# Two transformer layers with expert routing: first loads reordered, expert tile restaged, work around the seam moved

## The chip, the cores and the metric

The kernel runs on one core of a Trainium2 chip. The metric is device time in microseconds (us) for one execution; a time given for a kernel is the median of several executions. The profile comes from one execution, whose own time stands beside its span.

## The reference

Sixteen sequences `x` of 128 rows by 128 features go through two layers. Each layer is a cross-attention over the sequence's own context (120 rows) and then an expert network with eight experts, of which each row uses two:

```python
x = x + L0_xattn(layernorm(x), ctx)   # 16 heads of 8; a temperature per head from a small MLP over score statistics
x = x + L0_ffn(layernorm(x))          # rms_norm, router, top 2 of 8 experts: down(u * silu(gate)), weighted sum, skip
x = x + L1_xattn(layernorm(x), ctx)   # 8 heads of 128, a window of 64 dilated keys, softmax
x = x + L1_ffn(layernorm(x))          # router, top 2 of 8 small experts: gelu(x W1 + b1) W2 + b2
```

In the first expert network, `up` has 512 outputs (256 of `u`, 256 of `gate`) and `down` maps 256 to 128. All arithmetic of matrices is in 32 bit floats, with a few products split into halves.

## The kernel before, in words

Each engine has its own program, written out by hand: the order of the statements in an engine's block is the order in which that engine works, and `wait_ge(semaphore, value)` is the only tie between engines. `software_pipeline` runs a list of (lag, stage) pairs over the 16 sequences: in step s it calls each stage for sequence s minus its lag. `tile_pipeline` does the same over expert tiles.

Loads are issued from SP's queue (SyncE) and, for `x`, from ACT's. DMAs of one queue stand in the order in which they were issued.

- **The front.** SP issues 13 small loads (constants, the four weights of the first attention, biases, the MLP's weights, the router) on `ld_first`, then contexts 0 and 1, eight small loads, and then seven large loads (`large_loads`, 5.2 MB of expert and second-layer weights) with contexts 2 and 3 between them. PE waits for all 13 of `ld_first` before its first transpose (L1531), and turns and combines the MLP's weights (L1536 to 1546) before the first sequence. DVE computes the layer norm statistics of all 16 sequences (L998 to 1007) ahead of everything else; POOL makes `rstd0` of them.
- **Stage A, the first attention's scores.** Per sequence b: normalise (`a_norm`, DVE), turn x and context (`a_turn`, PE), copy (`a_turned`, ACT), project (`a_project`, PE), expand the keys by head (`a_expand`, POOL), 16 heads of scores in two halves (`a_scores`, PE), row maxima (DVE), 16 exponentials (`a_softmax`, ACT, L644), statistics (DVE). SP loads context b once the turning of b-2 is done (`load_ctx`), and with each context from the fourth on it issues a store of 768 KB of zeros (L461) that clears the rows of `by_expert`.
- **Stage B, the first attention's output**, 16 steps, with the router behind it. The sequences form two parts, of 7 and of 9. At step 13 DVE picks the experts of part 0 (`pick_experts`), PE ranks the rows (`rank`), and at step 14 DVE writes the rows' places (`place_rows`). POOL then scatters the normalised rows into `by_expert` in DRAM, one indirect DMA for a sequence and a choice: 14 for part 0 (`scatter`), two in each step from 15 on and six behind the pipeline. `tile_table` (14 small DVE operations on one partition) computes for each tile of 128 rows its expert and its first row.
- **The seam.** Behind stage B, PE and DVE make the second attention's bias rows (`attention_weights`), DVE picks and PE ranks part 1, and SP may load the first tile once the table of its part and all 14 scatters are there (L500, L501).
- **The tile stage**: 46 tiles, 21 of part 0 and 25 of part 1. Before the change a tile goes: load (SP), `ct_turn` (PE), `ct_turned` (DVE), `ct_up_project` (PE, one product with 512 moving columns, the tile's rows being stationary), `ct_gate` (ACT, silu), `ct_product` (DVE), `ct_turn_hidden` (PE, two transposes), `ct_hidden` (ACT), `ct_down_project` (PE), `ct_result` (DVE), store (SP). SP and PE read a value of the table into a register for every tile (L504, L1762). POOL scatters part 1 meanwhile, one scatter for each turned tile. From tile 28 on, every second tile also combines a sequence of part 0 (`c_combine`, statistics and norm on DVE, a transpose and a small product on PE).
- **Stage D**, second attention and second experts, until the end.

The tile's product before the change, with the expert number in a register:

```python
w = upT[:, bass.ds(tile_expert[n] * UP_TILES, UP_TILES), :].rearrange("p t c -> p (t c)")
nc.tensor.matmul(psum[:, n % 2, :], ct_xT[:, n % 2, :], w, start=True, stop=True).then_inc(ct_up, 1)
```

Of the kernel before, what the change touches and what calls it, by code (L numbers as in the profile page):

```python
# [16 lines left out]
P = 128  # L17
# [42 lines left out]
RING_C = 4  # L60

# [76 lines left out]
def build(nc, cols, t, out):  # L138
    with ExitStack() as ctx:
# [131 lines left out]
        ct_hT, ct_y = c_part(1792, (2, HID0)), c_part(2304, (RING_C, D))  # L271
# [19 lines left out]
        tile_tab = sb("tile_tab", [1, 2, 2, PARTS[1].tiles + 1], U32)  # L291
# [57 lines left out]
        def scored_at(ph, b):  # L349
# [6 lines left out]
        ld_first, ld_w, ld_late, ld_ctx = sem("ld_first"), sem("ld_w"), sem("ld_late"), [sem("ld_ctx0"), sem("ld_ctx1")]  # L356
# [20 lines left out]
        ct_xt, ct_xe, ct_up, ct_si, ct_hm, ct_ht, ct_he, ct_dn, ct_ye = (  # L377
            sem("ct_" + n) for n in ("xt", "xe", "up", "si", "hm", "ht", "he", "dn", "ye"))
# [16 lines left out]
        N_FIRST, N_W, N_LATE = 13, 15, 8 + NB  # L395
        block = ctx.enter_context(nc.Block())


        @block.sync
        def _(sp):  # L400
            first = [
                (cst[:, 0:cols["sel"][1]], t["consts"][:, 0:cols["sel"][1]]),
                (nat0[:, 0, :], t["L0_xattn_Wq"]),
                (nat0[:, 1, :], t["L0_xattn_Wk"]),
                (nat0[:, 2, :], t["L0_xattn_Wv"]),
                (nat0[:, 3, :], t["L0_xattn_Wo"]),
                (bq0, t["L0_xattn_bq"].rearrange("(p c) -> p c", c=1)),
                (bk0, t["L0_xattn_bk"].rearrange("(p c) -> p c", c=1)),
# [7 lines left out]
            assert len(first) == N_FIRST  # L416
            for dst, src in first:
                sp.dma_start(dst, src, allow_slow_non_contiguous=True).then_inc(ld_first, 16)


            def load_ctx(b, z):
                reused(sp, a_tps, b)
                sp.dma_start(craw[:, z, :], t["ctx_1024"][b]).then_inc(ld_ctx[z], 16)

            for b in range(2):
                load_ctx(b, b)
# [21 lines left out]
            for dst, src in small_loads:  # L448
# [8 lines left out]
            sp.wait_ge(k_picked, 1)  # L457
            with sp.Fori(2, NB // 2) as i:
                for z in range(2):
                    load_ctx(i * 2 + z, z)  # L460
                    sp.dma_start(by_expert[bass.ds((i * 2 + z - 4) * CLEAR_ROWS, CLEAR_ROWS), :].rearrange(  # L461
                        "(p a) d -> p a d", p=P), zeros.unsqueeze(1).to_broadcast([P, CLEAR_ROWS // P, D])).then_inc(zeroed, 16)
# [33 lines left out]
            def load_tile(n):  # L496
                h = int(n >= PARTS[1].first_tile)
                i = n - PARTS[h].first_tile
                if i == 0:
                    sp.wait_ge(k_tab, h + 1)  # L500
                    sp.wait_ge(scattered[h], 16 * PARTS[h].slots)  # L501
                if n >= RING_C:
                    sp.wait_ge(ct_xt, n - RING_C + 1)
                row = sp.value_load(tile_tab[0:1, h, 1, i:i + 1], min_val=0, max_val=ROWS - P)  # L504
                tile_rows[n] = row
                sp.dma_start(ct_x[:, n % RING_C, :], by_expert[bass.ds(row, P), :]).then_inc(ld_ct[n % RING_C], 16)
# [81 lines left out]
        TABLE_TILE = 6  # L588
# [20 lines left out]
        def _(act):  # L609
            for g in range(X_GROUPS):  # L610
# [101 lines left out]

            def ct_gate(n):
# [3 lines left out]
            def ct_hidden(n):  # L717
                act.wait_ge(ct_ht, n + 1)
                if n >= 2:
                    act.wait_ge(ct_dn, n - 1)  # L720
                nc.scalar.copy(ct_hT[:, n % 2, :], psum[:, 3, 0:HID0]).then_inc(ct_he, 1)
# [9 lines left out]
            def ct_tail(n):  # L731
                for late, stage in ((4, tail_evict("c")), (6, tail_scores("c"))):
# [4 lines left out]
            tile_pipeline([(1, ct_gate), (2, ct_hidden), (0, ct_halves), (0, ct_tail)])  # L737
# [47 lines left out]
        def _(pool):  # L785
# [13 lines left out]
            for g in range(X_GROUPS):  # L799
                of = slice(4 * g, 4 * g + 4)  # L800
                pool.wait_ge(ln0_ag, g + 1)
                nc.gpsimd.tensor_scalar(rstd0[:, of], mean0[:, of, 1], LN_EPS, None, ALU.add).then_inc(ln0_eps, 1)
                pool.wait_ge(ln0_eps, g + 1)
                nc.gpsimd.tensor_tensor(rstd0[:, of], rstd0[:, of], half_power.to_broadcast([P, 4]), ALU.pow
                                        ).then_inc(ln0_r, 1)

# [6 lines left out]
            def a_keep(b, z):  # L813
                pool.wait_ge(a_q, b + 1)
                nc.gpsimd.tensor_copy(qT[:, b, :], qs[:, z, :]).then_inc(a_qkeep, 1)

# [78 lines left out]
            def b_scatter(b, z):  # L895
                at = b - (ROUTE_B + 2 - 3)
                if 0 <= at and at * 2 < PARTS[0].slots:
                    for i in range(2 * at, 2 * at + 2):
                        scatter(0, i)
# [1065 lines left out]
```

## Time and profile before

| what | value |
|---|---|
| time, median of 3 (lowest to highest) | 505.67 us (505.07 to 506.78) |
| the profiled execution: its time, its span | 507.01 us, 505.2 us |
| PE busy, DVE busy, ACT busy, POOL busy | 83%, 70%, 53%, 40% of the span |
| mean granted TensorE clock | 0.949 of full speed |

Busy time of an engine is a share of the whole span; the stages have different limits, so each is read by itself. PE is TensorE's matmuls, PEld its weight loads, which run beside them; a 32 bit product is recorded as two loads and two matmuls, a transpose as one of each.

### The profile page before, as it was taken

How to read it: one execution, taken by the hardware profiler on the slowest of the kernel's cores; microseconds unless marked ns; L12 is line 12 of the kernel's file. 1: busy time of each engine (PE TensorE's matmuls, PEld its weight loads, DVE VectorE, ACT ScalarE, POOL GpSimd, SP SyncE). 2: the span in 40 equal slices, each digit the busy share in tenths (PEclk: the TensorE clock that was granted, in tenths of full speed). 3: DMA queues.
4: the chain of work that ended last, by engine and by line, in shares of the span. 5: the costliest groups of instructions: out<-in, count | busy, mean ns of one | idle time of the engine just before them, and what ended most of it. 6: DMA issues, size and time to landing. Idle time of an engine off the chain costs nothing.

```text
span 505.2 us, 11805 instructions
## 1 busy us (share of the span) xinstructions
PE 419.7 (83%) x3475; PEld 314.3 (62%) x3475; DVE 351.7 (70%) x1156; ACT 270.1 (53%) x890; POOL 204.3 (40%) x388
## 2 busy tenths in 40 slices
PE   1767777566799978758999899688999999998997
PEld 1423333343467756635566566578898889987787
DVE  5289999985288858535444765589888867787673
ACT  0399999983446624404333333247475575766521
POOL 4333453510044416754472562344646343314410
PEclk9989999959699979869999999989999999999999
DMA  6997466201000000112333331100000000000011
GB/s 138 242 328 213 140 187 173 41 1 33 4 5 6 5 3 19 37 58 85 91 95 84 95 94 54 43 21 12 23 12 11 2 1 1 3 0 2 1 42 43
DMA packets 54593, 30.92 MB, mean 61 GB/s; under 512 B 10237, under 2 KB 52103, under 8 KB 54535
## 3 DMA queue, kind: packets, MB, share of 16 engines
q1 hardware_dynamic: 49830, 24.82, 17.6%
q0 software_dynamic: 2048, 4.20, 2.9%
q10 hardware_dynamic: 2656, 1.18, 0.9%
q8 instruction: 30, 0.49, 0.4%
q14 instruction: 29, 0.23, 0.1%
HBM read 14.45 MB, written 15.73 MB: 60 GB/s over the span
## 4 chain that ended last, share of the span: by engine, by line
PE 53%; ACT 19%; DVE 13%; issue 9%; DMA 2%; SPq 2%; POOL 1%; POOLq 0%; DVEq 0%; ACTq 0%
PE psum L1773 8%; PE psum L1529 7%; ACT wa L644 7%; PE psum L1714 7%; ACT work L750 5%; PE psum L1811 5%; PE psum L1831 4%; PE psum L1820 3%; PE psum L1697 3%; PE psum L1790 3%; PE psum L1852 2%; PE psum L1899 2%; ACT work L769 2%; DVE scored L1065 2%; PE psum L1864 1%
## 5 line engine op out<-in xcount | busy, mean ns | idle before, releaser
L644 ACT ACTIVATE wa<-psum,negmax 128x120 f32<-128x120 f32 x256 | 68.2, 442 | 2.1 <-DVE negmax L1052 2.1
L750 ACT ACTIVATE work<-work,d 128x120 f32<-128x120 f32 x128 | 48.7, 384 | 13.2 <-DVE d L1454 13.2
L715 ACT ACTIVATE c_area<-psum 128x256 f32<-128x256 f32 x46 | 17.6, 383 | 67.8 <-PE psum L1773 67.8
L1773 PE MATMUL psum<-upT,c_area 128*128 x92 | 52.4, 652 | 0.0
L680 ACT ACTIVATE work<-psum 120x1024 f32<-120x1024 f32 x32 | 31.0, 1021 | 31.2 <-PE psum L1702 31.2
L1393 DVE TENSOR_TENSOR c_area<-psum,c_area 128x256 f32<-128x256 f32 x46 | 19.5, 423 | 40.4 <-ACT c_area L715 40.4
L1582 PE MATMUL psum<-wa 64*128 64x480 f32 x128 | 37.6, 670 | 11.6 <-issue 8.5
L824 POOL TENSOR_TENSOR wa<-kT,cst 128x960 f32<-128x960 f32 x16 | 28.6, 1788 | 45.4 <-ACT kT L623 45.4
L1065 DVE BATCH_NORM_STATS2 scored<-wa 128x6 f32<-128x240 f32 x128 | 43.3, 401 | 3.9 <-issue 2.9
L1529 PEld LDWEIGHTS psum<-cst,c_area 128*128 128x128 f32 x154 | 22.8, 149 | 35.3 <-issue 25.3
L1529 PE MATMUL psum<-cst,c_area 128*128 128x128 f32 x154 | 36.2, 286 | 7.2 <-DVE c_area L1387 4.3
L1052 DVE TENSOR_REDUCE negmax<-psum 128x8 f32<-128x960 f32 x32 | 36.7, 1146 | 6.6 <-PE psum L1582 6.6
L886 POOL DMA_INDIRECT by_expert<-scored,rows_at x32 | 31.3, 978 | 24.6 <-PE psum L1529 20.7
L941 POOL DMA_INDIRECT c_area<-by_expert,rows_at x32 | 31.8, 992 | 22.6 <-DMA by_expert<-c_area 15.1
L1820 PE MATMUL psum<-ctxT,work 128*128 128x120 f32 x256 | 33.3, 285 | 5.9 <-DVE work L1430 5.9
L1820 PEld LDWEIGHTS psum<-ctxT,work 128*128 128x128 f32 x256 | 31.5, 200 | 6.4 <-DVE work L1430 6.4
L1852 PEld LDWEIGHTS psum<-work 120*128 120x128 f32 x256 | 30.9, 191 | 2.9 <-issue 1.5
L1811 PE MATMUL psum<-xT,qk 128*128 128x128 f32 x256 | 32.1, 279 | 0.0
L1852 PE MATMUL psum<-work 120*128 120x128 f32 x256 | 31.3, 275 | 0.9 <-ACT xnT L698 0.9
L848 POOL TENSOR_TENSOR rstd<-mv,eps 128x1 f32<-128x1 f32 x16 | 3.3, 204 | 69.7 <-DVE mv L1178 69.7
L1529 PE MATMUL psum<-cst,work 128*120 128x128 f32 (+1 forms) x184 | 26.5, 293 | 5.4 <-issue 4.2
L1439 DVE TENSOR_TENSOR work<-psum,cst 128x480 f32<-128x480 f32 x32 | 19.5, 651 | 15.5 <-PE psum L1820 15.5
(280 smaller groups left out, 1075.0 us busy)
## 6 DMA issues: line engine op xcount, KB each, us to landing
by_expert<-work SPq DMA_DIRECT2D x12, 768.0 KB, 4.7
c_area<-by_expert SPq DMA_DIRECT2D x46, 64.0 KB, 1.9
by_expert<-c_area SPq DMA_DIRECT2D x46, 64.0 KB, 1.6
x<-in_x_dram ACTq DMA_DIRECT2D x4, 256.0 KB, 5.4
work<-in_L_ffn_w_down_dram SPq DMA_DIRECT2D x1, 1024.0 KB
wa<-mscratch SPq DMA_DIRECT2D x64, 2.0 KB
out_dram<-wa SPq DMA_DIRECT2D x8, 128.0 KB, 1.8
wa<-in_ctx_dram SPq DMA_DIRECT2D x16, 60.0 KB, 1.9
```

What stands on the lines that cost most here:

```text
L644: e = nc.scalar.activation(prob[:, z, head, :], psum[:, score_bank(b, half) + h // 4, (h % 4) * LK:(h % 4 + 1) * LK], ACT.Exp, bias=negmax ...
L750: e = nc.scalar.activation(e1[:, z, h, :], s1[:, z, h, :], ACT.Exp, bias=d8[:, z, 3, h:h + 1], accum_out=d8[:, z, 4, h:h + 1])
L941: nc.gpsimd.indirect_dma_start(y_rows[:, r, j, :], None, by_expert[:, :], bass.IndirectOffsetOnAxis(rows_at[:, h, i:i + 1], 0)).then_inc(l ...
L1052: nc.vector.tensor_reduce(negmax[:, z, :].rearrange("p (a c h) -> p a c h", a=2, c=2)[:, :, half], banks(score_bank(b, half), 2)[:, :, 0:4 ...
L1065: s = nc.vector.bn_stats(bnout[:, bass.ds(b * HALF0 + h // 2, 1), :].rearrange("p a s -> p (a s)"), prob[:, z, h:h + 2, :].rearrange("p h ...
L1529: return nc.tensor.transpose(dst, src, ident[0:k, 0:k])
L1582: m = nc.tensor.matmul(psum[:, score_bank(b, half) + g, 0:4 * LK], qs[rows, z, :], kexp[rows, z, 4 * half:4 * half + 4].rearrange("p i k - ...
L1714: m = nc.tensor.matmul(psum[32 * g:32 * g + 32, 4, c * LQ:(c + 1) * LQ], w, probT[:, z, 4 * g + i, :], start=(i == 0), stop=(i == 3))
L1773: nc.tensor.matmul(psum[:, n % 2, :], ct_xT[:, n % 2, :], w, start=True, stop=True).then_inc(ct_up, 1)
L1811: m = nc.tensor.matmul(psum[:, h // 4, (h % 4) * LQ:(h % 4 + 1) * LQ], qk1[:, h, :], xT[:, b, :], start=True, stop=True)
L1820: m = nc.tensor.matmul(psum[:, 2 + h // 4, (h % 4) * LK:(h % 4 + 1) * LK], q2[:, z, h, :], ctxT[:, b, :], start=True, stop=True)
L1852: m = nc.tensor.matmul(dst, a1T[:, z, h, :], vw[:, z, h, :], start=(h == 0), stop=(h == H1 - 1))
```

## The change

The front: `ld_first` shrinks to eight loads, five on SP (the identity and four weights) and three on ACT's queue behind the first quarter of `x`; six further loads get `ld_mlp`, behind contexts 0 and 1. ACT runs one exponential before it issues the other three quarters of `x`. Statistics are made for the first four sequences, the others behind the second `a_norm`; the MLP's turning and weights move into the steps of sequences 0 to 2. Contexts 2 to 5 are issued ahead of the large loads, which follow contexts 4 and 5 in two lots, each with a store of zeros behind it.

The tile: four products of 128 moving columns with the expert's weights stationary, so that the result comes out turned; the two transposes and `ct_hidden` go. ACT copies the tile's expert weights (128 by 512) into `ct_w` and takes over `ct_result`. Registers are read for four tiles at a time (`read_four`), now on ACT too. The seam: `tile_table` in five pieces, part 0's behind stage B, part 1's over tiles 4 to 8; the bias copies, `rank(1)` and `place_rows(1)` go into tiles 0 to 3; scatters start at step 14 with up to four in a step. Combining: sum in one tile, statistics in the next.

```diff
-        N_FIRST, N_W, N_LATE = 13, 15, 8 + NB
+        N_FIRST, N_MLP, N_W, N_LATE = 8, 6, 15, 8 + NB
...
+        def read_four(eng, column, n, top):
+            h = int(n >= PARTS[1].first_tile)
+            i = n - PARTS[h].first_tile
+            if i % 4:
+                return {}
+            if i == 0:
+                eng.wait_ge(k_tab, h + 1)
+            _, values = nc.values_load_multi_w_load_instructions(tile_tab[0:1, h, column, i:min(i + 4, PARTS[h].tiles)],
+                                                                 engines=[eng.engine], min_val=0, max_val=top,
+                                                                 skip_runtime_bounds_check_because=BOUNDED)
+            return {n + j: value for j, value in enumerate(values)}
...
+            for dst, src in (
+                    (ident, t["consts"][:, slice(*cols["ident"])]),
+                    (nat0[:, 0, :], t["L0_xattn_Wq"]),
+                    (nat0[:, 1, :], t["L0_xattn_Wk"]),
+                    (nat0[:, 2, :], t["L0_xattn_Wv"]),
+                    (nat0[:, 3, :], t["L0_xattn_Wo"])):
+                sp.dma_start(dst, src).then_inc(ld_first, 16)
...
+            load_ctx(2, 0)
+            for dst, src in small_loads[:4]:
                 sp.dma_start(dst, src, allow_slow_non_contiguous=True).then_inc(ld_w, 16)
-            for b in range(2, 4):
-                for dst, src in large_loads[2 * (b - 2):2 * (b - 1)]:
+            load_ctx(3, 1)
+            for dst, src in small_loads[4:]:
+                sp.dma_start(dst, src, allow_slow_non_contiguous=True).then_inc(ld_w, 16)
+            sp.wait_ge(k_picked, 1)
+            for b, of in ((4, large_loads[0:3]), (5, large_loads[3:])):
+                load_ctx(b, b % 2)
+                for dst, src in of:
                     sp.dma_start(dst, src).then_inc(ld_w, 16)
-                load_ctx(b, b % 2)
-            for dst, src in large_loads[4:]:
-                sp.dma_start(dst, src).then_inc(ld_w, 16)
+                clear(b)
...
-        TABLE_TILE = 6
+        TABLE_PIECES = 5
+        SCATTERS = {ROUTE_B + 1: range(2), ROUTE_B + 2: range(2, 5), ROUTE_B + 3: range(5, 9), ROUTE_B + 4: range(9, 11),
+                    ROUTE_B + 5: range(11, PARTS[0].slots)}
...
+            load_x(0)
+            rest = slice(cols["ident"][1], cols["sel"][1])
+            for dst, src in ((bq0, t["L0_xattn_bq"].rearrange("(p c) -> p c", c=1)),
+                             (bk0, t["L0_xattn_bk"].rearrange("(p c) -> p c", c=1)),
+                             (cst[:, rest], t["consts"][:, rest])):
+                act.dma_start(dst, src, allow_slow_non_contiguous=True).then_inc(ld_first, 16)
+            act.wait_ge(k_exp, 1)
+            nc.scalar.activation(small[:, 7, 0:1], euler[:, 0:1], ACT.Exp)
+            for g in range(1, X_GROUPS):
+                load_x(g)
...
+            def ct_weights(n):
+                staged.update(read_four(act, 0, n, NE - 1))
+                e = staged.pop(n)
+                if n >= 2:
+                    act.wait_ge(ct_up, n - 1)
+                nc.scalar.copy(ct_w[:, n % 2, :], upT[:, bass.ds(e * UP_TILES, UP_TILES), :].rearrange("p t c -> p (t c)")
+                               ).then_inc(ct_we, 1)
...
-            tile_pipeline([(1, ct_gate), (2, ct_hidden), (0, ct_halves), (0, ct_tail)])
+            tile_pipeline([(0, lambda n: ct_weights(n) if n < TILES else None), (1, ct_gate), (2, ct_result), (0, ct_halves), (0, ct_tail)])
...
+            x_stats(0)
             dve.wait_ge(w0_ps, 1)
             nc.vector.tensor_copy(w4T[:, :, :], psum[:, 0, :].rearrange("p (i d) -> p i d", i=4)).then_inc(w0_sb, 1)
...
             def a_norm(b, z):
-                if isinstance(b, int) and b == 1:
+                if b == 2:
+                    dve.wait_ge(w0_ps, 2)
+                    nc.vector.tensor_copy(w1T[:, :], psum[0:3, 4, 8:8 + DH0]).then_inc(w0_sb, 1)
...
+                if b == 1:
+                    for g in range(1, X_GROUPS):
+                        x_stats(g)
...
+            nc.vector.tensor_tensor(bqk[:, :], bqk1[:, 0], bqk1[:, 1], ALU.mult).then_inc(l1_dve, 1)
+            for piece in range(TABLE_PIECES):
+                tile_table(0, piece)
             pick_experts(1)
-            place_rows(1)
...
             def ct_route(n):
-                if n == TABLE_TILE:
-                    tile_table(1)
+                if n == 0:
+                    dve.wait_ge(l1_pe, L1_SUMS)
...
+                elif n == 1:
+                    place_rows(1)
...
+                elif n - 4 in range(TABLE_PIECES):
+                    tile_table(1, n - 4)
...
+            def c_parts(n):
+                for late, stages in ((0, (c_combine,)), (1, (c_stats, c_aggr)), (3, (c_norm,))):
...
-            tile_pipeline([(0, lambda n: ct_turned(n) if n < TILES else None), (1, ct_product), (3, ct_result), (0, ct_route),
-                           (0, lambda n: c_tail(lambda late: c_step(n, late), 2))])
+            tile_pipeline([(0, lambda n: ct_turned(n) if n < TILES else None), (1, ct_product), (0, ct_route),
+                           (0, c_parts)])
...
+                if b == 1:
+                    mlp_turns()
...
                                  ).then_inc(a_qkv, 1)
+                if b == 1:
+                    mlp_weights()
...
             def ct_up_project(n):
                 pe.wait_ge(ct_xe, n + 1)
+                pe.wait_ge(ct_we, n + 1)
...
-                w = upT[:, bass.ds(tile_expert[n] * UP_TILES, UP_TILES), :].rearrange("p t c -> p (t c)")
-                nc.tensor.matmul(psum[:, n % 2, :], ct_xT[:, n % 2, :], w, start=True, stop=True).then_inc(ct_up, 1)
-
-            def ct_turn_hidden(n):
-                pe.wait_ge(ct_hm, n + 1)
-                if n:
-                    pe.wait_ge(ct_he, n)
-                for j in range(DN_TILES):
-                    m = turn(psum[:, 3, j * P:(j + 1) * P], ct_h[:, n % 2, j * P:(j + 1) * P], P)
-                m.then_inc(ct_ht, 1)
+                for j in range(UP_TILES):
+                    m = nc.tensor.matmul(psum[:, n % 2, j * P:(j + 1) * P], ct_w[:, n % 2, j * P:(j + 1) * P], ct_xT[:, n % 2, :], start=True, stop=True)
+                m.then_inc(ct_up, 1)
...
+            tile_pipeline([(0, lambda n: ct_turn(n) if n < TILES else None), (0, ct_route), (1, ct_up_project), (2, ct_down_project),
+                           (0, lambda n: c_part(c_logits, c_step(n, 6))),
+                           (0, lambda n: c_part(c_turn, c_step(n, 4)))])
```

## Rows read from the trace of the kernel before

**Rows 1.** Busy time by engine in one stretch, stage A.

```profile
25.00:108.00 83.00, 55.75 (x266) 27.31 (x262) 76.82 (x199) 80.47 (x340) 33.66 (x58) 0.93 0.57 166
```

**Rows 2.** Timeline of the front: start, length, engine, line, operation; idle time before it.

```profile
2.61 0.43 SPq L418 DMA_DIRECT2D nat<-in_L_xattn_Wo_dram  x1
5.10 0.87 DVE L1002 BATCH_NORM_STATS2 wa<-x 128x6 f32<-128x128 f32 x4 [3.04 <-DMA x<-in_x_dram]
6.80 1.05 POOL L804 TENSOR_TENSOR rstd<-rstd,eps 128x4 f32<-128x4 f32 x1
9.83 1.31 PE L1529 MATMUL psum<-cst,nat 128*128 128x128 f32 x5 [9.83 <-DMA nat<-in_L_ffn_w_router_dram]
10.98 0.69 DVE L1010 COPY w4T<-psum 128x512 f32<-128x512 f32 x1 [0.77 <-PE psum L1529]
14.86 0.47 PE L1529 MATMUL psum<-cst,xn 128*128 128x128 f32 x1
15.61 1.28 ACT L632 ACT_TABLE_LOAD   x1 [15.61 <-PE psum L1529]
25.05 4.12 ACT L644 ACTIVATE wa<-psum,negmax 128x120 f32<-128x120 f32 x16 [0.23 <-DVE negmax L1052]
```

**Rows 3.** Timeline of ACT, the exponentials of two sequences of stage A.

```profile
57.42 4.27 ACT L644 ACTIVATE wa<-psum,negmax 128x120 f32<-128x120 f32 x16
...
98.38 4.44 ACT L644 ACTIVATE wa<-psum,negmax 128x120 f32<-128x120 f32 x16
```

**Rows 4.** Busy time in a short stretch; its last column is the DMA rate, GB/s.

```profile
30.00:32.00 2.00, 1.20 (x10) 0.93 (x10) 2.00 (x5) 2.00 (x10) 2.00 (x3) 1.00 1.16 323
```

**Rows 5.** DMA issues of the page: count, KB each, us to landing.

```profile
by_expert<-work SPq DMA_DIRECT2D x12, 768.0 KB, 4.7
```

**Rows 6.** Timeline of DVE and POOL around the first scatter.

```profile
190.88 0.18 DVE L1244 CAST rows_at<-small 128x14 uint32<-128x14 f32 x1
...
195.84 1.25 POOL L886 DMA_INDIRECT by_expert<-scored,rows_at  x1 [0.20 <-issue]
```

**Rows 7.** The chain of waits over the seam: start, length, what.

```profile
217.96 2.23 DMA by_expert<-scored,rows_at
...
222.42 1.87 DMA c_area<-by_expert
...
224.81 1.71 PE psum L1773 x2
```

**Rows 8.** The chain of waits over seven tiles of part 0 and 1.

```profile
264.53 0.96 PE psum L1773 x2
265.49 0.22 PE psum L1529 x2
265.71 0.45 PE psum L1790 x4
...
277.28 1.00 PE psum L1773 x2
```

**Rows 9.** The chain of waits, tiles with combining, eight tiles apart.

```profile
290.29 1.13 PE psum L1773 x2
...
307.33 1.06 PE psum L1773 x2
```

**Rows 10.** Timeline of PE: first products of stage D, eight of 128 columns.

```profile
318.90 1.95 PE L1811 MATMUL psum<-xT,qk 128*128 128x128 f32 x16
```

**Rows 11.** Instructions of one line, with ns least, median, most.

```profile
L1811 PEld LDWEIGHTS psum<-xT,qk x256: 192/192/333, 318.8 to 442.7; 128*128 128x128 f32 x128
```

**Rows 12.** The same for PE's register read, one for each tile.

```profile
L1762 PEldq TENSOR_LOAD <-tile_tab x46: 297/302/487, 220.0 to 311.8; - x46
```

**Rows 13.** Groups of ACT instructions in the tile stage: busy, mean ns, idle before.

```profile
L715 ACT ACTIVATE c_area<-psum 128x256 f32<-128x256 f32 x46 | 17.6, 383 | 67.8 <-PE psum L1773 67.8
L698 ACT COPY work<-psum 128x128 f32<-128x128 f32 x7 | 2.0, 284 | 0.0
L728 ACT CAST w_hi<-ew 128x512 fp32r<-128x512 f32 x1 | 0.6, 630 | 0.0
```

More of the change, by code:

```diff
@@ L60 @@
 RING_C = 4
+BOUNDED = ("an expert is the smaller of NE - 1 and a sum of ones; a tile's first row lies in its expert's region, which "
+           "holds every tile that the same table counts")
 def part_of(b):
@@ L415, in _ @@
             ]
[L416 to L426, printed above, removed]
+            assert len(mlp_loads) == N_MLP
+            for dst, src in mlp_loads:
+                sp.dma_start(dst, src, allow_slow_non_contiguous=True).then_inc(ld_mlp, 16)
             small_loads = [
@@ L731, in ct_tail @@
             def ct_tail(n):
-                for late, stage in ((4, tail_evict("c")), (6, tail_scores("c"))):
+                for late, stage in ((5, tail_evict("c")), (7, tail_scores("c"))):
                     b = c_step(n, late)
@@ L895, in b_scatter @@
             def b_scatter(b, z):
[L896 to L899, printed above, removed]
+                for i in SCATTERS.get(b + 3, ()):
+                    scatter(0, i)
             software_pipeline(pool, [(0, b_stage), (3, tail_rstd("b")), (3, b_scatter)], peel=NB)
-            for i in range(2 * (NB - (ROUTE_B + 2 - 3)), PARTS[0].slots):
-                scatter(0, i)
             weight_exp(0)
@@ L996, in _, with x_stats @@
             i.then_inc(consts_set, 1)
-            bn0 = wa[:, 0:NB * 6].rearrange("p (b s) -> p b s", b=NB)
-            for g in range(X_GROUPS):
+            bn0 = small[:, 0, 0:NB * 6].rearrange("p (b s) -> p b s", b=NB)
+            def x_stats(g):
                 dve.wait_ge(ld_x[g], 16)
@@ L1421, in c_tail @@
                             stage(b, b % 2)
-            tile_pipeline([(0, lambda n: ct_turned(n) if n < TILES else None), (1, ct_product), (3, ct_result), (0, ct_route),
-                           (0, lambda n: c_tail(lambda late: c_step(n, late), 2))])
+            def c_parts(n):
+                for late, stages in ((0, (c_combine,)), (1, (c_stats, c_aggr)), (3, (c_norm,))):
+                    b = c_step(n, late)
+                    if b is not None:
+                        for stage in stages:
+                            stage(b, b % 2)
+            tile_pipeline([(0, lambda n: ct_turned(n) if n < TILES else None), (1, ct_product), (0, ct_route),
+                           (0, c_parts)])
             def d_queries(b, z):
@@ L1551, in a_turn @@
                 pe.wait_ge(ld_ctx[z], (b - z + 2) * 8)
-                if not isinstance(b, int) or b >= 1:
+                if b == 0:
+                    pe.wait_ge(w0_sb, 1)
+                else:
                     pe.wait_ge(a_xc, b)
+                if b == 1:
+                    mlp_turns()
                 h = b - (NB - H1)
@@ L1577, in run @@
                     pe.wait_ge(a_kexp, b + 1)
+                    if b == 0 and half == 1:
+                        pe.wait_ge(w0_sb, 7)
                     if 2 * b + half >= SCORE_RING:
```

228 lines of the change are left out of this document (109 added, 119 removed).

## The prediction

> **What bounds the kernel now.** I read the busy times by stretch first, to see which engine each stage leans on, then the timeline or the chain of waits inside the stages that the change touches.
>
> The front is a chain, not a busy engine. PE stands still until 9.83, released by the router's load, the last of the thirteen of `ld_first` [rows 2]. It then spends 10.98 to 14.86 on the MLP's weights and reaches the first sequence's turning at 14.86; ACT adds a table load of 1.28 in front of its first copy, and the first exponentials start at 25.05 [rows 2]. From there ACT sets the pace of stage A: it is busy for 80.5 of 83.0 us [rows 1], and the sequences follow each other every (98.38 - 57.42) / 8 = 5.12 us [rows 3]. So an earlier first exponential moves the whole of stage A by as much, as long as the contexts arrive. Between 25.05 and 57.42 lie six sequences and 32.37 us, 1.65 more than 6 x 5.12: that much was lost to late data.
>
> The seam is a chain through POOL: the last scatter of part 0 is issued at 217.96 and lands 2.23 later, the first tile lands 1.87 after 222.42, and the first up product starts at 224.81 [rows 7].
>
> In the tile stage PE is the bound. In the chain of waits there is almost nothing but its products: up 0.96, two transposes 0.22, down 0.45 [rows 8], and seven tiles from 264.53 to 277.28 give 1.82 a tile, which leaves 0.19 for the turning and the handing over. With combining, eight tiles take 307.33 - 290.29 = 17.04, or 2.13 a tile [rows 9]. From the first up product (224.81) to stage D's first product (318.90) it is 94.1 us [rows 7, 10].
>
> **The front, part by part.** `ld_first` now holds five loads on SP, whose fifth is issued by 3.04 [rows 2], and three on ACT's queue behind a quarter of x. That quarter was used at 5.10 among all the other loads [rows 2]. The last of the eight cannot land before 3.04 + 1.87 = 4.9 (the landing of rows 7), and hardly after 6.5, the 5.10 with some 0.2 MB of constants and a landing behind it. I take 5.8. Then as before 1.15 to PE's four transposes being out (9.83 to 10.98), 0.69 for DVE's copy [rows 2], 0.4 for the normalising: turning at 8.1, where it was 14.86. The statistics don't hold it: `rstd0` was ready 2.75 after x arrived (5.10 to 6.80 + 1.05) [rows 2], so about 7.
>
> From the turning to the exponentials it was 25.05 - 14.86 = 10.19. ACT's table load (1.28) goes, since the warming exponential loads it while ACT waits. The MLP's 3.88 of work comes back: its turning stands ahead of sequence 1's, its products (`mlp_weights`) behind sequence 1's projection and so ahead of sequence 0's scores. They wait for a DVE copy that stands behind the statistics of twelve sequences, three groups of 1.25 (0.87 + 0.38), which wait for three quarters of x that ACT issues only after its table load, by about 6. I expect them done by 12 and PE there at 14, so that this wait costs nothing; if x were 3 us later, all scores would be. Some 0.7 of the 3.88 falls into PE's waits for ACT's copies, so 3.2 count. 10.19 - 1.28 + 3.2 = 12.1, first exponentials at 20.2, **4.85 earlier**.
>
> Then the contexts. Contexts 2 to 4 go ahead of the large loads and are safe. Context 6 stands on SP's queue behind 5.24 MB of large loads, two stores of 768 KB of zeros [rows 5], the constants and two contexts: 7.2 MB, issued from about 19. The rate with everything in flight was 323 GB/s [rows 4], so 22 us: it lands at 41.5. Sequence 6's turning stands in PE's order between the two halves of sequence 4's scores, due about 1 us before 20.2 + 4 x 5.12 = 40.7. Late by some 2 to 3, I take 2.5; the kernel before lost 1.65 there, so 0.85 is given back. **Front: -4.0**, between 0 (all of it lost to late contexts) and -7 (MLP hidden, no stall).
>
> **The seam.** The places of part 0's rows are known at 191.06, and the first scatter came at 195.84 [rows 6]; now POOL may start in that step, 4.2 earlier. The train of 14 took 22.1 with three of POOL's small `rstd` groups in it [rows 6, 7]; now it has four and a copy, but less idling: I take 0.6 more. These groups wait behind up to four scatters, so the norms of sequences 14 and 15 come later; DVE's order behind them (`tile_table`, about 3.6 long, then `pick_experts`) still ends before the last scatter has landed, and on PE and ACT only the drain of stage B waits with them. So tile 0 loads 3.6 earlier. `rank(1)` on PE, about 1.5, now lies between tile 0's turning and the first up product. **Seam: -2.1**, between 0 and -4.2.
>
> **The tile.** PE loses two transposes (0.22) and changes one product of 512 columns for four of 128 with their own weights. Stage D has eight such products in 1.95 including the tail [rows 10], so four are 0.90 to 0.97; I take 0.92. 0.19 + 0.92 + 0.45 = 1.56 a tile. Below that lies 1.46, with the gaps closed; above, 1.82, if something else keeps the pace. PE reads registers for four tiles at once; a read is 0.30 [rows 12], and whether one instruction or four are issued the trace of before cannot tell.
>
> ACT takes over: the copy of weights, bounded by 0.63 for a cast of the same size [rows 13], the silu 0.38, the result 0.28 [rows 13]. 1.29 in 1.56 fits. Its order is weights of tile n, silu of n-1, result of n-2. `ct_weights` waits for the product two tiles back, which is done when ACT gets there; behind it waits only a silu, which has a tile's length of slack before down needs its product. `ct_result`, now on ACT, may wait for a store four tiles old (landed long before), with the next weights behind it. POOL's 18 scatters of part 1 need a turned tile each and take about 1.3, less than a tile.
>
> With combining, DVE's chain in a tile halves and loses `ct_result`, so the extra falls from 0.31 to what PE itself does for it, one transpose and one small product in two tiles: 0.20, between 0 and 0.31. 1.76 a tile.
>
> Sum: 27 x 1.56 = 42.1; 18 x 1.76 = 31.7; about 1.5 because the first three tiles run at the lower level of PE's clock, 1.2 GHz, after a seam in which PE mostly waited (an up product took 1.71 there against 0.96 [rows 7, 8]); 0.5 for the table's pieces; 2.5 for the last tile's silu, product and down. 78.3 against 94.1: **-15.8**. Bounds: 1.46 and 1.60 give 72.7 (-21.4), 1.82 and 2.13 give 92.0 (-2.1). Stage D only shifts.
>
> **Together** -4.0 - 2.1 - 15.8 = -21.9 on the profiled execution's 507.0 (span 505.2 and 1.8 around it): 485.1. That execution lies 1.3 above the median, so 483.8.
>
> **Rivals.** *ACT becomes the tile's bound.* If the register reads stand in its path (0.30 each, four for four tiles) it has 1.6 a tile, with two small copies for the combining and some 0.2 of handing over 1.8 to 2.0. 27 x 1.8 + 18 x 2.0 + 4.5 = 89.1, so -5.0 in place of -15.8: 494.6. For it: ACT's work grows from two short instructions to three longer ones. Against: it idled 67.8 us in these tiles [rows 13] and nothing it does is due within the tile. 17 in 100.
>
> *The contexts take the front back.* The zeros and large loads drain slower than 323 GB/s, or context 5 is late as well: no gain before stage B, 487.8. For: all of that traffic now falls into stage A's first sequences instead of ahead of them. 12 in 100.
>
> *Weight loads bind PE: slower.* Four products need eight loads of 0.192 [rows 11], 1.54; if they don't hide behind such short products, up takes 1.54 + 0.85 = 2.4, the tile 3.0, and the stage 27 x 3.0 + 18 x 3.2 + 4.5 = 143, which is 49 more than before: 507 + 49 - 6.1 = 550 on the profiled execution, 549 on the median. It decides from a mean tile of (94.1 + 6.1 - 4.5) / 45 = 2.13 on. Against: sixteen loads of 0.192 are 3.1 us, and in stage D they fit with their eight products into 1.95 [rows 10], so there they do hide. 3 in 100. The Trainium skill's page "TensorE: Matmul & The Clock Gate" (section "Back-to-back issue gap") states about 81 ns for a product of 128 columns against 131 for one of 512 in a stream with weight loads. By that ratio, 4 x 81 / 131 = 2.5, this up product would grow from 0.96 to an estimated 2.4, the same place; rows 8 and 10 (0.96 against half of 1.95) disagree with it for these 32 bit products, and the measurement decides.
>
> *More than forecast*: 1.46 and 1.6 a tile, and contexts in time: 476. 11 in 100.
>
> **Numbers.** The forecast, 478 to 490, has the remaining 57 in 100. The range of 8 in 10 takes in the ACT rival and the better case: 474 to 497. This kernel's measurement can tell about 0.3%, 1.5 us, from no change. Only the weight rival is slower (0.03); no change would need the tile at its upper bound and the front and seam lost at once (0.01); faster 0.96.
>
> **What would show it.** Front: PE's first transpose near 5.8, exponentials near 20; ACT idle near sequence 4. Seam: first scatter near 191, scatter and load times 3 to 4 earlier relative to stage B's end. Tile: up in eight loads and products, 1.56 from tile to tile in the chain of waits, PE's products in it; ACT's copy or register reads there instead would mean the first rival. Wrong above all if the chain in the tiles goes through ACT, or if stage A starts early and ends where it did.

## The result, and the profile after

The changed kernel takes 486.2 us (median of 9 runs, 484.2 to 490.4) against 505.7 (10 runs, 504.8 to 506.8): a ratio of 0.962 with a 95% interval of 0.959 to 0.965. Forecast were 483.8, in a range of 474 to 497. The profiled execution took 486.6 with a span of 484.8, where the kernel before had 505.2: 20.4 less, with 21.9 forecast. All times and ratios are of fast runs; one slow run, 496.7 us at a granted clock of 0.893, of the experiment with contexts 5 and 6 on ACT's queue, is left out. The sum is close, but its terms are not: the front missed by 6.6, and the other three by 1.5 to 2.1 the other way. In parts, by the profile:

| stretch | before | after | change | forecast |
|---|---|---|---|---|
| start to the end of stage A (ACT's table load) | 108.22 | 110.85 | +2.6 | -4.0 |
| from there to the first up product | 116.6 | 113.0 | -3.6 | -2.1 |
| tile stage, to the first product of stage D | 94.1 | 76.2 | -17.9 | -15.8 |
| stage D | 186.3 | 184.8 | -1.5 | 0 |

**The front** starts earlier, as meant, and ends later. The timeline of ACT and PE of the changed kernel (start, length, engine, line, operation, idle before it):

```profile
2.76 1.28 ACT L643 ACT_TABLE_LOAD   x1 [2.76 <-issue]
...
7.16 1.11 PE L1575 MATMUL psum<-cst,nat 128*128 128x128 f32 x4 [7.16 <-DMA nat<-in_L_xattn_Wo_dram]
...
9.32 0.47 PE L1575 MATMUL psum<-cst,xn 128*128 128x128 f32 x1 [1.04 <-DVE xn L1084]
...
21.59 2.12 ACT L676 ACTIVATE wa<-psum,negmax 128x120 f32<-128x120 f32 x8 [0.23 <-DVE negmax L1096]
...
59.88 2.38 ACT L676 ACTIVATE wa<-psum,negmax 128x120 f32<-128x120 f32 x8
...
110.85 1.28 ACT L687 ACT_TABLE_LOAD   x1
```

The row of the kernel before that answers to the last one:

```profile
108.22 1.28 ACT L655 ACT_TABLE_LOAD   x1
```

The transposes of W start at 7.16 (9.83 before), the first sequence is turned at 9.32 (14.86), the first exponentials start at 21.59 (25.05) [rows 2]. But sequence 6, at 59.88, is 2.5 behind the 57.42 of [rows 3]. Between the two lie 38.29 us, 7.6 more than six times 5.12; before it was 1.65 more. PE's timeline shows where: it stands 2.95 ahead of the turning of sequence 5 and 5.17 ahead of that of sequence 6.

```profile
38.05 0.30 PE L1575 MATMUL psum<-cst,xn 128*128 128x128 f32 x1 [2.95 <-issue]
...
48.09 0.44 PE L1575 MATMUL psum<-cst,xn 128*128 128x128 f32 x1 [5.17 <-issue]
```

The only thing that a turning needs and that comes so late is its context. SP's own timeline shows those of sequences 4, 5 and 6 (`wa`) among the large loads and the zeros. An issue that takes microseconds is one in which SP was held up:

```profile
21.05 0.35 SPq L429 DMA_DIRECT2D wa<-in_ctx_dram  x1
21.69 2.74 SPq L479 DMA_DIRECT2D work<-in_L_ffn_w_up_dram  x2
24.48 3.91 SPq L479 DMA_DIRECT2D work<-in_L_ffn_w_down_dram  x1
28.44 2.35 SPq L432 DMA_DIRECT2D by_expert<-work  x1
30.84 3.46 SPq L429 DMA_DIRECT2D wa<-in_ctx_dram  x1
...
40.06 2.96 SPq L481 DMA_DIRECT2D work<-in_consts_dram  x1
43.40 0.37 SPq L429 DMA_DIRECT2D wa<-in_ctx_dram  x1
```

The first of the large loads in the kernel before:

```profile
13.28 2.83 SPq L452 DMA_DIRECT2D work<-in_L_ffn_w_up_dram  x2
```

The rate at which these bytes moved in the changed kernel (last column, GB/s):

```profile
24.00:48.10 24.10, 13.20 (x55) 6.07 (x54) 19.04 (x52) 18.64 (x79) 9.31 (x15) 0.87 1.08 324
```

**The seam.** Chain of waits from the weights of the next layer (L1699) to the first up product (L1828), and POOL's first and last scatter:

```profile
218.43 3.50 PE psum L1699 x16
221.94 0.41 PE psum L1575
...
223.55 0.26 PE psum L1575
223.81 0.89 PE psum L1828 x8
```

```profile
194.81 1.25 POOL L932 DMA_INDIRECT by_expert<-scored,rows_at  x1 [0.20 <-issue]
...
217.25 0.96 POOL L932 DMA_INDIRECT by_expert<-scored,rows_at  x1 [0.30 <-issue]
```

Against [rows 6, 7] the first scatter is 1.0 earlier, though stage A ended 2.6 later: 3.7 within stage B. The train takes 22.4 (22.1 before). From the last scatter's issue to the first up product it is 6.6, where it was 6.9. PE turns tiles 0 and 1 before the first up product; in the kernel before it stood ahead of each of the two for its load:

```profile
223.05 0.47 PE L1529 MATMUL psum<-cst,c_area 128*128 128x128 f32 x1 [1.52 <-DMA c_area<-by_expert]
224.34 0.47 PE L1529 MATMUL psum<-cst,c_area 128*128 128x128 f32 x1 [0.81 <-DMA c_area<-by_expert]
```

So the load at 222.42 in [rows 7] is that of tile 1, and tile 0 was turned 5.1 after the last scatter's issue; now it is 4.7. The chain no longer comes from the scatter but from stage B's last norm and PE's weights behind it.

**The tiles.** A plain tile in the chain of waits (L1828 up, L1839 down, L1575 turning):

```profile
255.25 0.89 PE psum L1828 x8
256.15 0.45 PE psum L1839 x4
256.60 0.11 PE psum L1575
256.70 0.89 PE psum L1828 x8
```

1.45 from up to up, where [rows 8] had 1.82, and nothing between the products. Up is four products with their own weights in 0.89. ACT makes PE stand once, 1.34 at tile 5. It then worked off three casts, in front of the weights of that tile (L752), which in the kernel before lay beside PE's work:

```profile
230.04 1.05 ACT L768 CAST vo_hi<-vo 128x1024 fp32r<-128x1024 f32 x1
230.98 0.62 ACT L770 CAST w_hi<-ew 128x512 fp32r<-128x512 f32 x1
231.50 0.62 ACT L771 CAST rows_r<-wa 128x512 fp32r<-128x512 f32 x1
232.02 0.62 ACT L752 COPY work<-upT 128x512 f32 x1
```

In the tiles with combining the chain goes once through POOL, as POOL issues a gather (L983) only behind a small `rstd` group that waits for DVE:

```profile
283.49 0.19 DVE work L1212
...
284.03 0.56 POOL work L896
...
285.02 1.04 POOL c_area L983
...
286.37 2.67 DMA c_area<-by_expert,rows_at
...
289.06 0.36 DVE x L1446
```

Fifteen of them from 269.11 to 295.43 make 1.75 a tile; [rows 9] had 2.13.

**Stage D** is the same work. Its first 20 us ran at a granted clock of 1.00 (2.4 GHz) here, and at 0.91 on average before (the column in front of the last two; the first line is the changed kernel's):

```profile
300.00:320.00 20.00, 14.17 (x116) 13.47 (x117) 14.89 (x35) 7.33 (x33) 10.74 (x17) 1.00 0.12 30
```

```profile
318.90:338.90 20.00, 14.14 (x107) 13.57 (x106) 13.82 (x34) 6.27 (x32) 9.97 (x14) 0.91 0.13 34
```

### The profile page after: what moved, and what is told of

Same layout as the page of the kernel before. It is cut to its first block, busy times and chain, and to the rows that moved or that the text cites. A ratio compares the mean times of both kernels' runs of the same rounds, so it can differ in the third digit from the quotient of the medians.

```text
span 484.8 us, 11833 instructions
## 1 busy us (share of the span) xinstructions
PE 405.2 (84%) x3659; PEld 328.1 (68%) x3659; DVE 342.4 (71%) x1110; ACT 294.9 (61%) x937; POOL 203.3 (42%) x384
## 4 chain that ended last, share of the span: by engine, by line
PE 54%; ACT 19%; issue 9%; DVE 9%; POOL 4%; DMA 2%; SPq 1%; POOLq 0%; DVEq 0%; ACTq 0%
PE psum L1828 8%; ACT wa L676 8%; PE psum L1575 6%; ACT work L792 6%; PE psum L1774 6%; PE psum L1865 5%; PE psum L1885 4%; PE psum L1839 4%; PE psum L1874 3%; PE psum L1757 3%; POOL by_expert L932 2%; PE psum L1906 2%; PE psum L1953 2%; PE psum L1640 2%; ACT work L811 2%
## 5 line engine op out<-in xcount | busy, mean ns | idle before, releaser
L1828 PE MATMUL psum<-c_area,work 128*128 128x128 f32 x368 | 49.4, 277 | 1.3 <-issue 1.3
L1640 PE MATMUL psum<-wa 64*128 64x480 f32 x128 | 39.3, 698 | 10.9 <-issue 7.7
L1828 PEld LDWEIGHTS psum<-c_area,work 128*128 128x128 f32 x368 | 44.7, 192 | 1.6 <-issue 1.5
L983 POOL DMA_INDIRECT c_area<-by_expert,rows_at x32 | 31.7, 992 | 13.3 <-issue 7.5
L1874 PE MATMUL psum<-ctxT,work 128*128 128x120 f32 x256 | 31.7, 277 | 5.8 <-DVE work L1476 5.8
L1874 PEld LDWEIGHTS psum<-ctxT,work 128*128 128x128 f32 x256 | 30.0, 192 | 6.4 <-DVE work L1476 6.4
L1575 PE MATMUL psum<-cst,work 128*120 128x128 f32 (+1 forms) x184 | 26.5, 293 | 5.4 <-issue 4.2
L752 ACT COPY work<-upT 128x512 f32 x46 | 28.6, 623 | 3.6 <-issue 2.3
L785 ACT COPY work<-psum 120x1024 f32<-120x1024 f32 x16 | 16.2, 1012 | 23.6 <-PE psum L1885 23.5
L1865 PEld LDWEIGHTS psum<-xT,qk 128*128 128x128 f32 x256 | 29.9, 192 | 0.8 <-issue 0.8
```

What stands on the lines that cost most here:

```text
L983: nc.gpsimd.indirect_dma_start(y_rows[:, r, j, :], None, by_expert[:, :], bass.IndirectOffsetOnAxis(rows_at[:, h, i:i + 1], 0)).then_inc(l ...
L1575: return nc.tensor.transpose(dst, src, ident[0:k, 0:k])
L1640: m = nc.tensor.matmul(psum[:, score_bank(b, half) + g, 0:4 * LK], qs[rows, z, :], kexp[rows, z, 4 * half:4 * half + 4].rearrange("p i k - ...
L1828: m = nc.tensor.matmul(psum[:, n % 2, j * P:(j + 1) * P], ct_w[:, n % 2, j * P:(j + 1) * P], ct_xT[:, n % 2, :], start=True, stop=True)
L1865: m = nc.tensor.matmul(psum[:, h // 4, (h % 4) * LQ:(h % 4 + 1) * LQ], qk1[:, h, :], xT[:, b, :], start=True, stop=True)
L1874: m = nc.tensor.matmul(psum[:, 2 + h // 4, (h % 4) * LK:(h % 4 + 1) * LK], q2[:, z, h, :], ctxT[:, b, :], start=True, stop=True)
```

## Experiments

Four questions: is it the order on SP's queue that makes stage A end late; does the front as changed lose; is the seam's gain that of the scatters; and how near is ACT to being the tile's bound. Medians and ratios are against the kernel before; "lots" is the first experiment. The first four are built on the changed kernel; from the fifth on, each has the lots in it too.

**Large loads in lots.**

```
-for b, of in ((4, large_loads[0:3]), (5, large_loads[3:])):
+for b, of in ((4, large_loads[0:1]), (5, large_loads[1:2]), (6, large_loads[2:3]), (7, large_loads[3:5]),
+              (8, large_loads[5:7]), (9, ())):
     load_ctx(b, b % 2)
...
-    clear(b)
```

The constants for the routing follow behind context 9, and all twelve stores of zeros from there on.

> The changed kernel with the large loads in five lots of 1 MB, each behind one context (4 to 8), the constants for the routing behind context 9, and the twelve stores of zeros from there on. Theory A, the order on SP's queue: contexts 5 and 6 were late because 7.1 MB stood ahead of them; with 1 MB per sequence PE no longer stands 2.95 and 5.17 us for them, sequences 4 to 6 follow in about 5.1 each, stage A ends some 6 us earlier and the kernel takes 480. Theory B, the transfers as such: the bytes are only moved, the stall comes back at sequences 7 to 12, and the time stays at 485 to 487. Forecast of the prediction's own size (0.85 lost to context 6): a gain of 1 at most, 485.

478.7 us (477.5 to 483.1), 0.948 (0.944 to 0.952). The exponentials of sequences 4 to 6:

```profile
43.04 4.26 ACT L680 ACTIVATE wa<-psum,negmax 128x120 f32<-128x120 f32 x16
48.22 4.23 ACT L680 ACTIVATE wa<-psum,negmax 128x120 f32<-128x120 f32 x16
53.36 4.26 ACT L680 ACTIVATE wa<-psum,negmax 128x120 f32<-128x120 f32 x16
```

The rows are 5.16 apart on average, and PE waits for no context, here or later. The first exponentials start at 22.03, and stage A ends at 104.17, 6.7 earlier than in the changed kernel. Theory A holds. The bytes are the same; moved, they cost nothing.

**Contexts 5 and 6 on ACT's queue**, nothing else moved.

```
+if b in (3, 4):
+    act.dma_start(craw[:, z, :], t["ctx_1024"][b + 2]).then_inc(ld_ctx[z], 16)
```

> The changed kernel with contexts 5 and 6 issued by ACT on its own queue, right behind its copies of sequences 3 and 4, and all else on SP as it was: the same bytes are in flight. Theory A, the order on SP's queue: the two contexts land within some 3 us of their issue at 31 and 36, PE's stalls of 2.95 and 5.17 go, and the kernel takes about 480.5 (ACT pays 0.35 an issue). Theory B, the transfers as such: with 300 to 350 GB/s in flight a small load takes as long on any queue, most of the stall stays, 484 to 486.

483.8 (482.4 to 484.6), 0.956 (0.954 to 0.959); stage A ends at 107.74, 3.1 earlier than in the changed kernel. The time is nearer to theory B's; by the trace it is theory A. Context 5, issued by ACT at 30.26, is turned at 35.70 with PE not waiting, and 6 at 40.11 (38.05 and 48.09 in the changed kernel). What is left is context 7, which stayed on SP behind the same bytes and went out at 43.71:

```profile
35.70 0.47 PE L1581 MATMUL psum<-cst,xn 128*128 128x128 f32 x1
...
40.11 0.33 PE L1581 MATMUL psum<-cst,xn 128*128 128x128 f32 x1
...
50.16 0.45 PE L1581 MATMUL psum<-cst,xn 128*128 128x128 f32 x1 [3.74 <-issue]
```

So the stall moves to the next load on the queue. From 30 to 42 us 302 to 346 GB/s were moving, and a load on the other queue landed within 5.5 of its issue all the same. The Trainium skill's page "DMA: Bandwidth & Descriptors" (section "Issuing engines are not separate DMA queues") says that DMAs of all issuing engines interleave on the same 16 engines, and that issuing from several saves only the sequencer's time. Here it saved more, the place in the line; the measurement decides.

**The two early stores of zeros moved behind the last context**, large loads as changed.

```
-                clear(b)
...
+            for b in range(4, 6):
+                clear(b)
```

> The changed kernel with only the first two stores of zeros (768 KB each) moved behind the last context; the large loads stay as changed, 3.1 MB behind context 4 and 2.1 MB behind context 5. Theory, bytes ahead on the queue at about 0.3 MB a microsecond: context 5 comes 2.5 earlier and PE's stall of 2.95 goes; context 6 has 5.6 MB in place of 7.2 ahead of it, comes 5 earlier and is still 2 to 3 late; so 5 to 6 of the 8.1 of stalls go, and the kernel takes 481 to 482 (478.7 with the loads in lots). Rival, stores do not hold up loads: no change, 486.

480.9 (479.4 to 482.8), 0.951 (0.948 to 0.954).

```profile
36.18 0.30 PE L1576 MATMUL psum<-cst,xn 128*128 128x128 f32 x1 [0.86 <-issue]
...
43.87 0.45 PE L1576 MATMUL psum<-cst,xn 128*128 128x128 f32 x1 [3.41 <-issue]
```

The stalls are 0.86 and 3.41 in place of 2.95 and 5.17: 3.9 of the 8.1 went, where 5 to 6 were expected, and stage A ends at 106.43, 4.4 earlier. The two contexts are turned 1.9 and 4.2 earlier, with 0.79 and 1.57 MB less ahead of them. So stores do hold up the loads behind them, and the rival is out; a microsecond was won for each 0.37 to 0.42 MB here, not for each 0.3.

**The front of the kernel before**, with the new seam and tiles.

> The changed kernel with the front of the kernel before (all of its first loads, preparation, large loads and zeros in the old order), and the new seam and tiles. Theory: the front as changed loses 2.5 us net (first exponentials 3.46 earlier, but 6 us lost to contexts 5 and 6), so this kernel is faster than the changed one by 2 to 3, about 483.7. Rival, the prediction's front (4.0 won): 490. Rival, no net effect of the front: 486.

484.2 (480.8 to 487.1), 0.957 (0.954 to 0.961); stage A ends at 108.69. The changed front costs about 2 us, where 4.0 were forecast as a gain. The two intervals just meet, so the time alone would not carry this; the ends of stage A do.

**Three quarters of x behind the first eight loads**, with the lots.

```
+            act.wait_ge(ld_first, 16 * N_FIRST)
             for g in range(1, X_GROUPS):
                 load_x(g)
-
-            act.wait_ge(ld_first, 16 * N_FIRST)
```

> The kernel with the large loads in lots, and three quarters of x issued by ACT only when the first eight loads have landed. Theory: Wo landed at 7.16 in place of 5.8 because 768 KB of x ran beside it (272 to 325 GB/s from 5 to 8 us); without them the first transpose starts at 5.7 to 6.0 and everything behind it 1.0 to 1.3 earlier, so 1.1 less than the kernel with lots alone, 478.9. Rival, the landing time is that of the five W loads themselves: first transpose at 7 again and no change; and the statistics of x, late by then, could hold the scores: up to 1 slower.

479.0 (476.0 to 481.3), 0.946 (0.942 to 0.949): not to be told from lots alone. The transposes start at 6.87, and at 6.59 and 7.01 in the two later kernels with it, against 7.07 to 7.64 in the seven kernels that have the new front without it. So x beside them holds the W loads up, but by half a microsecond or so, not by 1.3. Stage A ends 1.3 earlier than with lots alone and stage D starts 1.4 earlier; stage D's first 20 us then ran at 0.91, not 1.00, and the span is 477.5 again.

**The scatters where they were before.**

```
-SCATTERS = {ROUTE_B + 1: range(2), ROUTE_B + 2: range(2, 5), ROUTE_B + 3: range(5, 9), ROUTE_B + 4: range(9, 11),
-            ROUTE_B + 5: range(11, PARTS[0].slots)}
+SCATTERS = {ROUTE_B + 2 + i: range(2 * i, 2 * i + 2) for i in range(4)}
...
+            for i in range(8, PARTS[0].slots):
+                scatter(0, i)
```

> The kernel with the large loads in lots, and the scatters of part 0 where the kernel before had them (two a step, from one step later on; six behind stage B's last step). Theory: the seam's gain is the earlier first scatter, POOL's train of 14 keeps its length of some 22 us, so the last scatter, tile 0 and everything behind come 3 to 4 later: 482. Rival: PE's drain of stage B and the weights of the next layer, which end at 214.58 in the kernel with lots, set the first tile's turning anyway, and the scatters had slack: up to 1 slower, 479 to 480.

484.3 (482.2 to 487.6), 0.955 (0.951 to 0.959): 5.6 more than lots alone. The profiled execution is 8.3 longer than that of lots (spans of 485.8 and 477.5). The first scatter comes 4.5 later, the last one 2.8, the first up product 3.1: as the theory had it, and the scatters had some 0.3 of slack (tile 0 is turned 2.5 later). The rest lies in the tiles, 80.2 by the timeline in place of 76.4, and in stage D, 1.4 longer. PE stood 8.78 up to tile 0's turning at 217.11, its clock was granted at 0.50 (1.2 GHz) from 216 to 224, and the first tiles ran at that:

```profile
219.56 1.71 PE psum L1833 x8
...
222.20 2.00 PE psum L1833 x8
...
225.28 1.35 PE psum L1833 x8
...
227.18 0.89 PE psum L1833 x8
```

In the changed kernel the lower clock (0.50 from 214 to 222) falls on the weights of the next layer (3.50 for L1699; the same sixteen take 1.91 in the kernel before), and the first up product already takes 0.89.

**One register read for each tile on ACT.**

```
-staged.update(read_four(act, 0, n, NE - 1))
-e = staged.pop(n)
...
+e = act.value_load(tile_tab[0:1, h, 0, i:i + 1], min_val=0, max_val=NE - 1)
```

> The kernel with the large loads in lots, and ACT reading the expert's number for each tile by itself, in place of four with one read of 0.31. Theory, the first rival of the prediction made to happen: ACT has 1.27 of work in a tile of 1.45; a read of 0.30 with 0.17 of register work for each tile gives 1.74 and ACT becomes the bound: plain tiles of 1.75, and combining ones of 1.9, so the stage of 76.4 grows by 8 to 12 and the kernel takes 487 to 491. Rival: ACT's sequencer reads ahead while the engine works, so that nothing is added: 478.7.

482.9 (482.1 to 484.3), 0.954 (0.951 to 0.957): 4.2 slower than lots alone, half of the least that was expected; the tile stage takes 80.6 by the timeline in place of 76.4. A row of ACT's timeline recurs in every tile: ACT stands 0.39 ahead of the weights, with the read and its register work in between:

```profile
240.04 0.62 ACT L759 COPY work<-upT 128x512 f32 x1 [0.39 <-issue]
240.57 0.38 ACT L764 ACTIVATE c_area<-psum 128x256 f32<-128x256 f32 x1
240.84 0.26 ACT L770 COPY c_area<-psum 128x128 f32<-128x128 f32 x1
241.48 0.62 ACT L759 COPY work<-upT 128x512 f32 x1 [0.38 <-issue]
```

The plain tile becomes 1.5 (13 tiles in 19.56) and not 1.74, as ACT's instructions overlap their neighbours by some 0.1 each. That puts ACT's work level with PE's: from 230 to 250 us the chain of waits still holds PE's products alone, every second up at 0.98 in place of 0.89; from 253 to 259 it goes through ACT's read, weights, silu and result. In the changed kernel ACT makes 13 reads for 46 tiles: one instruction brings four values.

```profile
L410 ACTq TENSOR_LOAD <-tile_tab x13: 290/309/514, 218.9 to 295.1; - x13
```

So the first rival's mechanism is real, though ACT is the bound in a part of the stage only, and reading four at once keeps it off.

**Gathers ahead of POOL's small groups.**

```
-for late, stage in ((1 + h, tail_rstd), (3 + h, tail_keep)):
+for late, stage in ((3 - h, tail_rstd), (5 - h, tail_keep)):
```

> The kernel with the large loads in lots, and POOL issuing the gathers of part 0 two sequences further ahead of its small rstd and copy groups. Theory: the combining tiles (1.73 on average, where the plain ones take 1.45 and PE's own extra work is 0.15) wait for gathers that POOL issues only behind the rstd group of the sequence before; ahead of them they land in time, 16 tiles take some 1.60, and the kernel is 1.5 to 2.5 faster, 476.5. Rival: POOL's throughput of 3.6 a sequence is the limit whatever the order, or DVE's chain is: no change, 478.7.

478.2 (477.4 to 479.0), 0.944 (0.942 to 0.947). Fifteen combining tiles take 24.04, or 1.60, as expected, and the tile stage 74.1 in place of 76.4. The whole gains less (0.5 by the medians, which their intervals don't tell apart): in the profile stage D began at 0.91 again and took 185.9 in place of 184.8, and stage A ended 0.6 later.

**All three.**

> Large loads in lots, three quarters of x behind the first eight loads, and the gathers further ahead, all three. If each gives what its theory says and nothing takes it back: 475 to 476.5. If stage D takes back the microsecond of the later x, as it seemed to do in the kernel with that alone, 476.5 to 477.5.

477.1 (475.9 to 477.4), 0.942 (0.940 to 0.944), with stage D at 0.91 in the profile: the second of the two cases.

**And ACT's casts spread.**

```
 if n == ROUND_TILE:
...
+    nc.scalar.copy(vo_hi[:, 0:H1 // 2, :], vo1[:, 0:H1 // 2, :])
+elif n == ROUND_TILE + 3:
+    nc.scalar.copy(vo_hi[:, H1 // 2:, :], vo1[:, H1 // 2:, :]).then_inc(rounded, 1)
+elif n == ROUND_TILE + 6:
...
+elif n == ROUND_TILE + 9:
```

> The kernel with all three (lots, later x, gathers ahead), and ACT's three casts of tile 4 (1.05, 0.62 and 0.62, one of them now in two halves) spread over tiles 4, 7, 10 and 13. Theory: in the changed kernel PE stands 1.34 at tile 5 because ACT's casts lie ahead of the weights of that tile; ACT has some 0.3 to spare in each tile of 1.45, so a cast of 0.6 alone is made good within two tiles or so and the stall goes: 1.0 to 1.3 faster, 476. Rival, ACT has no slack and the stalls are only spread: 477.1 again.

474.7 (473.6 to 475.4), 0.938 (0.936 to 0.940). PE's stall at tile 5 is gone (up to up 1.45 there, 2.79 in the changed kernel), and the tile stage goes from 74.0 to 73.1, close to what was expected. The whole gains 2.4, more than the casts explain: in the profiles stage D, at 1.00, is 0.8 shorter, and the stretch from stage A's end to the first up product 1.5 shorter, with stage A 0.9 longer, none of which the edit touches. This kernel beats the changed one by 2.4%, both by medians (474.7 / 486.2).

## Why the prediction was right, and where it was wrong

**The front: the step that failed** is "Late by some 2 to 3, I take 2.5 ... so 0.85 is given back". Given back were 7.6 - 1.65 = 5.9. The mechanism was named, and its size was wrong. Context 6 was to land at 41.5 and landed by 48.09, 6.6 later. Of this, 2.7 is the start: SP issued the bytes from 21.69 on, not 19, as context 4 waits for a turning and all that is behind it waits too. Another 2.3 is the time until they flowed (54 GB/s from 22 to 24 us). The rate was as forecast, 324 GB/s from 24.0 to 48.1. The last 1.6 can be estimated from the bytes: 300 GB/s over the 26.4 us from 21.69 are 7.9 MB, and 7.2 stood ahead of context 6, so some 0.7 MB of what was issued behind it moved beside it. And context 5, which had no term of its own, has 3.9 MB ahead and was late by 2.95. The rival "the contexts take the front back" said just this, but stopped at no gain; nothing makes such a stall end where the gain ends. The large loads had been going out since 13.28 in the kernel before; in the changed one they go out 8.4 later, while the sequences start 3.5 earlier. That the order on SP's queue is the cause is shown from three sides, by lots, by the zeros and by ACT's queue. It was also the prediction's own sign of being wrong: stage A starts early and ends where it did, or later.

Within the front, the landing of the first loads was 7.16 and not 5.8. The prediction counted the constants, and not the rest of x, beside the five loads; the experiment gives x a bit under half of that, and what the rest is stays open. From turning to exponentials it took 12.27, with 12.1 forecast, and the MLP's wait for DVE's statistics cost nothing, as forecast.

**The seam** gained 3.6, with 2.1 forecast. The scatter's start was right in the sign and near in size (3.7, forecast 4.2), and the train grew 0.3 instead of 0.6. The third term failed: `rank(1)` was to add 1.5 between tile 0's turning and the first up product. It lies there, with 1.2, but behind the last scatter the way to the first up product became 0.3 shorter and not longer. The prediction took the load at 222.42 in [rows 7] for the first tile's, and so did not see that PE stood there twice, 1.52 and 0.81, for the loads of tiles 0 and 1, with register reads of SP ahead of both. SP now reads its table ahead of the wait for the scatters, and the first load leaves 2.4 behind the last scatter's issue, where it was 3.3 (SP's timeline: 219.64 and 221.26). PE's weights, with their 3.50, take half of these 0.9 back, as PE turns tile 0 only when they are done. This is read from the two traces; no run takes it apart.

**The tiles** were right in mechanism: PE stays the bound, the two transposes and the hand-overs go. A plain tile came to its lower bound of 1.45, not 1.56, since the gaps of 0.08 closed altogether and up took 0.89 in place of 0.92; over 27 tiles that is 3.0. With combining it was 1.75, forecast 1.76. The 1.5 for the lower clock was not paid here, since it fell on other work; the experiment with the scatters shows that it can be. The table's pieces cost 0.4 (0.5 forecast). Behind the last up product it is 3.2, with 2.5 forecast. On the other side, 1.34 for ACT's casts had no term: on an engine that had idled they were free, and on one with 0.3 to spare in a tile they are not.

**The rivals.** ACT did not become the bound, and the register read showed by how little: with 0.39 more a tile it shares the chain with PE. The weight loads did not bind PE: eight loads of 0.192 ran beside eight passes in 0.89, so the estimate of 2.4 from the Trainium skill's page "TensorE: Matmul & The Clock Gate" (section "Back-to-back issue gap") is refuted for these 32 bit products. Stage D's 1.5 was in no term of the forecast.

So the sum hit by luck: an error of +6.6 in the front met -2.1 in the tiles, -1.5 in the seam and -1.5 in stage D. A sum that comes out right is no evidence for its terms.

## What to carry to other kernels

When loads are moved behind others on a queue, list for each load that something will wait for the bytes ahead of it, and count from the time when the first of them can really go out and flow: that was 5.0 of the 6.6 us here, and the rate was none of it. Give every such load a term, not only the last. When a chain of waits names a load, find out whose it is. An engine that takes over work in a tight loop must be counted with everything else in its order there, the odd casts and the register reads too.

## What the runs showed of the hardware

- With over 300 GB/s in flight, loads of 60 KB on ACT's queue landed within 5.5 us of their issue and in time, while the next one on SP's queue, with 7.9 MB ahead of it, made PE stand 3.74. Among these bytes SP's issue itself took up to 3.9 us, where 0.35 is usual.
- One register read brings four values in 0.31 us, as long as a read of one (0.30 in [rows 12]).
- The first 20 us of stage D ran at a granted clock of 0.91 in seven of the twelve profiled kernels (stage D 185.4 to 186.3) and at 1.00 in the other five (184.8 to 184.9): the same work, 0.6 to 1.5 us apart. Why is open. For a change of half a microsecond ahead of that stage, the total is no judge and the stage's own length is.
- A stop of PE of 8.78 us ahead of its tile stage was followed by a granted clock of 0.50 from 216 to 224, and the tile stage took 3.8 us more: three up products took 5.06, where three take 2.67 at the full clock, and the first down 0.85 in place of 0.45.
